# First tile of x ahead of Wv's last row, early weights split in smaller parts, and later steps reordered

**Trace summary.** The page is one execution under the profiler, slowest core; times in us unless marked ns, Lnnn a source line. Parts: engine busy times, 40 slices in busy tenths (PEclk is TensorE's granted clock), DMA queues, the critical chain, the costliest instruction groups (busy, mean ns, idle before and its releaser), DMA issues.

```text
span 322.6 us, 5016 instructions; the slowest of 8 cores (295.2 to 322.6 us)
## 1 busy us (share of the span) xinstructions
PE 313.6 (97%) x1963; PEld 202.2 (63%) x1963; DVE 246.3 (76%) x341; ACT 213.0 (66%) x360; POOL 3.7 (1%) x10
## 2 busy tenths in 40 slices
PE   8799999999999999999999999999999999987996
PEld 3244888888878577576586678667554444444655
DVE  2678698799996987777777889899859648379762
ACT  4553385699976986876876997979968345271200
POOL 0010100000000000000000000000000000000000
PEclk9988888888888888888888999999999999999999
DMA  7998688615696796884773986886969999940011
GB/s 169 316 331 275 242 301 254 205 45 95 151 257 129 217 171 108 247 189 77 245 165 90 264 198 98 249 192 138 264 185 237 158 308 240 326 174 0 2 65 67
DMA packets 43096, 60.01 MB, mean 186 GB/s; under 512 B 34752, under 2 KB 35392, under 8 KB 37824
## 3 DMA queue, kind: packets, MB, share of 16 engines
q1 hardware_dynamic: 43072, 59.68, 70.5%
HBM read 50.24 MB, written 1.05 MB: 159 GB/s over the span
## 4 chain that ended last, share of the span: by engine, by line
PE 79%; DMA 11%; ACT 4%; DVE 3%; SPq 2%; issue 1%; ACTq 0%; DVEq 0%
PE psum L846 26%; PE psum L847 26%; PE psum L848 26%; DMA raw<-w_pieces 9%; ACT w_s L390 2%; DMA raw<-wv_units 2%; DVE w_s L559 2%; SPq L325 1%; PE psum L912 1%; ACT e_s L440 1%; DVE p_s L665 0%; DVE xt_s L603 0%; ACT w_s L384 0%; SPq L305 0%; ACT e_s L429 0%
## 5 line engine op out<-in xcount | busy, mean ns | idle before, releaser
L559 DVE SCALAR_TENSOR_TENSOR w_s<-raw,w_s 128x2048 f16<-128x2048 f32 (+2 forms) x49 | 101.4, 2072 | 23.8 <-ACT w_s L390 15.4
L390 ACT ACTIVATE w_s<-raw 128x2048 f16<-128x2048 f32 x40 | 76.1, 1903 | 21.0 <-DMA raw<-w_pieces 18.1
L846 PE MATMUL psum<-xt_s,w_s 128*128 128x256 f16 x256 | 75.6, 295 | 0.0
L847 PE MATMUL psum<-xt_s,w_s 128*128 128x256 f16 x256 | 75.6, 295 | 0.0
L848 PE MATMUL psum<-xt_s,w_s 128*128 128x256 f16 x256 | 75.6, 295 | 0.0
L846 PE MATMUL psum<-w_s,o_s 128*128 128x512 f16 x128 | 49.9, 390 | 0.0
L847 PE MATMUL psum<-w_s,o_s 128*128 128x512 f16 x128 | 49.9, 390 | 0.0
L848 PE MATMUL psum<-w_s,o_s 128*128 128x512 f16 x128 | 49.9, 390 | 0.0
L440 ACT ACTIVATE e_s<-e_s,row_bias 128x256 f32<-128x256 f32 x64 | 31.5, 496 | 0.0
L647 DVE TENSOR_TENSOR e_s<-e_s,mask_t 128x1024 f32<-128x1024 f32 x16 | 19.6, 1223 | 15.4 <-ACT e_s L429 15.4
L846 PEld LDWEIGHTS psum<-xt_s,w_s 128*128 128x128 f16 x256 | 27.0, 105 | 4.9
(11 more groups left out here) (111 smaller groups left out, 480.1 us busy)
## 6 DMA issues: line engine op xcount, KB each, us to landing
raw<-w_pieces SPq DMA_DIRECT2D x40, 1024.0 KB, 9.4
raw<-wv_units SPq DMA_DIRECT2D x7, 512.0 KB, 10.3
x_s<-x SPq DMA_DIRECT2D x1, 1024.0 KB, 16.1
ctx_raw<-ctx_units SPq DMA_DIRECT2D x3, 256.0 KB, 9.8
out_x<-x_s SPq DMA_DIRECT2D x3, 256.0 KB, 2.2
ag_raw<-gate_a SPq DMA_DIRECT2D x1, 548.0 KB, 12.1
raw<-wv_units SPq DMA_DIRECT2D x2, 256.0 KB, 4.1
bt_raw<-b_up SPq DMA_DIRECT2D x1, 512.0 KB, 14.5
```

What stands on the lines that cost most here:

```text
L390: nc.scalar.activation(piece(n, 0), raw[:, n % NRAW, :], ACT.Copy, scale=WS).then_inc(w_hi, 1)
L559: nc.vector.scalar_tensor_tensor(low, src, scale, high, ALU.mult, ALU.subtract).then_inc(low_set, 1)
L846: mm(dst, st_hi, mv_hi, start=start, stop=False)
L847: mm(dst, st_hi, mv_lo, start=False, stop=False)
```

**Old kernel.**

| | before |
|---|---|
| time, median of 2 runs | 324.92 us (323.44 to 326.39) |
| the profiled execution's own time | 324.38 us |
| its span, slowest core | 322.6 us |
| spans of cores 0 to 7 | 322.5, 319.8, 295.2, 297.6, 321.3, 322.6, 320.5, 319.0 us |
| mean granted clock of cores 0 to 7 | 0.907, 0.907, 0.999, 1.000, 0.906, 0.906, 0.907, 0.907 |
| busy: TensorE, VectorE, ScalarE | 313.6, 246.3, 213.0 us |
| moved by DMA | 60.01 MB, mean 186 GB/s |

**Reference program.**

```
q = rope((layernorm(x) @ Wq).reshape(b, t, 32, 128))
k = rope((ctx @ Wk).reshape(b, t, 8, 128))
v = (ctx @ Wv).reshape(b, t, 8, 128)
logits = 30 * tanh(einsum('btkgd,bTkd->bkgtT', q, k) * 0.0884 / 30)
weights = softmax(where(mask, logits, -1e30))
attn = einsum('bkgtT,bTkd->btkgd', weights, v).reshape(b, t, 4096) @ Wo
x = x + tanh(g_xattn) * attn
# FFN on layernorm(x)
base = xf @ W_base.T + b_base
w = softmax(xf @ W_gate.T) - sigmoid(xf @ W_thr.T + b_thr) / 8      # kept where >= 0, then normalised
moe = einsum('nd,erd->ner', xf, A), weighted by w, times B, times 2
out = x + tanh(g_ffn) * (base + moe)
```

**Modification.**

- Context parts 0 and 1 are issued from ScalarE's queue in place of SyncE's. x's tile 0 is loaded ahead of Wv's last row, tile 1 after K0; the identity is a load of its own, ahead of x's tile 1, and cosine and sine come after K1.
- Rows 0, 1 and 2 of Wv are split in two halves of 512 columns each.
- K0, K1 and Q0 are split by heads (128 x 1024 each) and the layout of K and Q pieces is head by head, so that a projection of a head waits for its half alone.
- Tile 0 of x is normalised before K0's low parts; its transposes come before keys(0), those of tile 1 after the first head of K1.
- In steps 0, 2 and 3 the low part of a piece lies between K's cosine and sine products, and K's high and low parts come after the softmax weights.
- In step 4 the weighted values come ahead of the queries.
- The gates' loads and their tanh, with the threshold's bias, move from the start to steps 5 and 7.

```diff
...
+BY_HEADS = 3
...
+WV_SPLITS = tuple((c, a, a + D // 2) for c in range(3) for a in (0, D // 2)) + tuple((c, 0, D) for c in range(3, DC))
...
+VALUES_FIRST = 4
+SCALARS = 5
...
-        def split_count(n):
...
-            return n - K0 + 1
+        def split_count(n, h=HPP - 1):
...
+            k = n - K0
+            return k + min(k, BY_HEADS) * (HPP - 1) + (h + 1 if k < BY_HEADS else 1)
...
+        def head_cols(h):
+            return slice(h * DC * DH, (h + 1) * DC * DH)
...
-                    sp.wait_ge(wv_lo, CPP * (n - NRAW + 1) + 1)
+                    sp.wait_ge(wv_lo, wv_splits_through(CPP * (n - NRAW + 1) - 1, D))
...
-                sp.dma_start(ctx_raw[:, c0:c1, :], ctx_unit(ctx_units, i)).then_inc(ctx_in[i], 16)
+                if i >= 2:
+                    sp.dma_start(ctx_raw[:, c0:c1, :], ctx_unit(ctx_units, i)).then_inc(ctx_in[i], 16)
...
+                        if c == DC - 1:
+                            sp.dma_start(x_s[:, 0, :], x[:, 0, :]).then_inc(x_in[0], 16)
...
             sp.dma_start(mask_u8[:, :, :], mask_t_in).then_inc(mask_in, 16)
             load_piece(K0)
-            sp.dma_start(x_s[:, :, :], x).then_inc(x_in, 16)
-            sp.dma_start(tab[:, :], tables).then_inc(tab_in, 16)
+            sp.dma_start(ident, tables[:, 2 * S:2 * S + P]).then_inc(ident_in, 16)
+            sp.dma_start(x_s[:, 1, :], x[:, 1, :]).then_inc(x_in[1], 16)
             load_piece(K0 + 1)
-            sp.dma_start(gates[:, 0:1], g_xattn.partition_broadcast(P)).then_inc(g_in, 16)
-            sp.dma_start(gates[:, 1:2], g_ffn.partition_broadcast(P)).then_inc(g_in, 16)
+            sp.dma_start(tab[:, 0:2 * S], tables[:, 0:2 * S]).then_inc(tab_in, 16)
...
             for s in range(NS):
...
+                if s == SCALARS:
+                    sp.dma_start(gates[:, 0:1], g_xattn.partition_broadcast(P)).then_inc(g_in, 16)
+                    sp.dma_start(gates[:, 1:2], g_ffn.partition_broadcast(P)).then_inc(g_in, 16)
+                    sp.dma_start(gates[:, 6:7], b_thr.partition_broadcast(P)).then_inc(g_in, 16)
...
+            inverse_std(0)
...
             nc.gpsimd.tensor_copy(mask_t[:, :, :], mask_u8[:, :, :]).then_inc(mask_set, 1)
-            for n in range(T):
+            for n in range(1, 2 * T):
...
-            inverse_std(T)
-            inverse_std(T + 1)
...
+            for i, (c0, c1) in enumerate(CTX_PARTS[:2]):
+                act.dma_start(ctx_raw[:, c0:c1, :], ctx_unit(ctx_units, i)).then_inc(ctx_in[i], 16)
...
-            def wv_high(u):
-                c, a, b = WV_UNITS[u]
+            def wv_high(j):
+                c, a, b = WV_SPLITS[j]
...
-                act.wait_ge(wv_in[u], 16)
+                for u, (cu, first, end) in enumerate(WV_UNITS):
+                    if cu == c and first <= a < end:
+                        act.wait_ge(wv_in[u], 16)
...
+            def head_high(n, h):
+                act.wait_ge(raw_in[n % NRAW], 16 * (n // NRAW))
+                nc.scalar.activation(piece(n, 0)[:, head_cols(h)], raw[:, n % NRAW, head_cols(h)], ACT.Copy, scale=WS
+                                     ).then_inc(w_hi, 1)
...
             def v_high(i):
...
-                for u, (c, _, _) in enumerate(WV_UNITS):
+                for j, (c, _, _) in enumerate(WV_SPLITS):
...
-                        wv_high(u)
-            piece_high(K0)
+                        wv_high(j)
+            for h in range(HPP):
+                head_high(K0, h)
             v_high(0)
             v_high(1)
-            piece_high(K0 + 1)
+            xt_high(0)
+            for h in range(HPP):
+                head_high(K0 + 1, h)
             v_high(2)
             v_high(3)
-            xt_high(0)
+            for h in range(HPP):
+                head_high(PLACE["q", 0], h)
...
-            piece_high(PLACE["q", 0])
...
-            act.wait_ge(g_in, 32)
-            nc.scalar.activation(gates[:, 2:4], gates[:, 0:2], ACT.Tanh).then_inc(tanh_g, 1)
...
-                if s in K_TURN_STEPS:
-                    k_high(K_TURN_STEPS[s])
...
                     weights_high(s)
+                if s in K_TURN_STEPS:
+                    k_high(K_TURN_STEPS[s])
                 if 2 <= s < NS + 2:
...
+                if s == SCALARS + 2:
+                    act.wait_ge(g_in, 48)
+                    nc.scalar.activation(gates[:, 2:4], gates[:, 0:2], ACT.Tanh).then_inc(tanh_g, 1)
...
-            def wv_low(u):
-                c, a, b = WV_UNITS[u]
+            def wv_low(j):
+                c, a, b = WV_SPLITS[j]
...
-                dve.wait_ge(wv_hi, u + 1)
+                dve.wait_ge(wv_hi, j + 1)
...
+            def head_low(n, h):
+                dve.wait_ge(w_hi, split_count(n, h))
+                scaled_low(piece(n, 1)[:, head_cols(h)], raw[:, n % NRAW, head_cols(h)], WS, piece(n, 0)[:, head_cols(h)],
+                           w_lo)
...
             def v_low(i):
...
-            def rope(matrix, i):
+            def rope(matrix, i, parts=("cos", "sin")):
...
-                nc.vector.tensor_tensor(a, src, cos.unsqueeze(1).broadcast_to(wide), ALU.mult).then_inc(rope_a, 1)
-                nc.vector.tensor_tensor(b, b, sin.unsqueeze(1).broadcast_to(wide), ALU.mult).then_inc(rope_b, 1)
+                if u >= 2 and TURNS[u - 2][0] == "k":
+                    dve.wait_ge(k_lo, TURNS[u - 2][1] + 1)
+                if "cos" in parts:
+                    nc.vector.tensor_tensor(a, src, cos.unsqueeze(1).broadcast_to(wide), ALU.mult).then_inc(rope_a, 1)
+                if "sin" in parts:
+                    nc.vector.tensor_tensor(b, b, sin.unsqueeze(1).broadcast_to(wide), ALU.mult).then_inc(rope_b, 1)
...
                 context_low(i)
-                for u, (c, _, _) in enumerate(WV_UNITS):
+                for j, (c, _, _) in enumerate(WV_SPLITS):
...
-                        wv_low(u)
+                        if c == DC - 1:
+                            dve.wait_ge(x_in[0], 16)
+                            statistics([0])
+                        wv_low(j)
+            normalise(0)
...
-            piece_low(K0)
-            dve.wait_ge(x_in, 16)
-            statistics(range(T))
+            for h in range(HPP):
+                head_low(K0, h)
+            dve.wait_ge(x_in[1], 16)
+            statistics([1])
             v_low(0)
             v_low(1)
-            for n in range(T):
-                normalise(n)
-            piece_low(K0 + 1)
+            head_low(K0 + 1, 0)
+            normalise(1)
+            for h in range(1, HPP):
+                head_low(K0 + 1, h)
             xt_low(0)
             xt_low(1)
             v_low(2)
-            piece_low(PLACE["q", 0])
+            for h in range(HPP):
+                head_low(PLACE["q", 0], h)
             v_low(3)
...
                     q_low(s + 1)
                 if s in K_TURN_STEPS:
-                    rope("k", K_TURN_STEPS[s])
-                    rope_sum("k", K_TURN_STEPS[s])
+                    rope("k", K_TURN_STEPS[s], ["cos"])
...
+                if s in K_TURN_STEPS:
+                    rope("k", K_TURN_STEPS[s], ["sin"])
+                    rope_sum("k", K_TURN_STEPS[s])
...
                     scale_sums(s)
...
-                if s in K_TURN_STEPS:
-                    k_low(K_TURN_STEPS[s])
...
                     weights_low(s)
+                if s in K_TURN_STEPS:
+                    k_low(K_TURN_STEPS[s])
                 if 2 <= s < NS + 2:
...
+                if s == SCALARS + 2:
+                    dve.wait_ge(tanh_g, 1)
+                    nc.vector.tensor_scalar(gates[:, 4:5], gates[:, 2:3], 1.0 / (OS * WS), None, ALU.mult)
+                    nc.vector.tensor_scalar(gates[:, 5:6], gates[:, 3:4], 1.0 / WS, None, ALU.mult)
+                    nc.vector.tensor_scalar(gates[:, 7:8], gates[:, 6:7], 0.5, None, ALU.mult).then_inc(setup, 1)
...
+                pe.wait_ge(w_lo, split_count(n, h))
...
-                    pe.wait_ge(w_lo, split_count(n))
...
-                    cols = slice(c * HPP * DH + h * DH, c * HPP * DH + (h + 1) * DH)
+                    cols = slice((h * DC + c) * DH, (h * DC + c + 1) * DH)
...
             warm_up()
             values()
+            pe.wait_ge(ident_in, 16)
+            transposes(0)
...
-            pe.wait_ge(tab_in, 16)
-            transposes(0)
+            project("k", 1, ct, 0)
...
-            keys(1)
+            for h in range(1, HPP):
+                project("k", 1, ct, h)
             for s in range(2):
...
             for s in range(NS - 2):
...
+                if s == VALUES_FIRST:
+                    weighted_values(s - 2)
                 queries(s + 2, 0)
                 queries(s + 2, 1)
-                if s >= 2:
+                if s >= 2 and s != VALUES_FIRST:
...
-        return np.asarray(w).reshape(DC, P, -1, HPP * DH).transpose(2, 1, 0, 3).reshape(-1, P, PW)
+        return np.asarray(w).reshape(DC, P, -1, HPP, DH).transpose(2, 1, 3, 0, 4).reshape(-1, P, PW)
```

(20 more changed lines are left out.)

**Estimate beforehand.** TensorE bounds the kernel, busy 313.6 of 322.6 us on the slowest core. About 1.1 us from the split, some 0.4 from landing, less about 0.3 for the third row, sum to 1.2 us: 323.7 us, within 321.0 to 326.3.

**Effect.** Change in run time: -6.5%.

The kernel after takes 305.28 us (median of 11 runs, 303.54 to 325.43), the kernel before 326.33 us (10 runs, 323.20 to 326.99). The ratio is 0.9355, with a 95% interval of 0.9309 to 0.9401: 6.4% faster.

A forecast was written before the change was run, and what follows sets the result against it.

The forecast's parts named there:

- That the clock of 0.81 is part of the kernel's ground, and only TensorE's waits can move the end.: Whole kernel: TensorE works gapless from Wv's second row, at clock 0.85 then 0.81; only shortening its few waits helps.
- set nothing: On the two full-clock cores more waits go, but they end 25 us sooner and don't decide the kernel's time.
- The wait for Wv's second row shrinks, worth 1.2 us.: TensorE's 2.29 us wait before that row: split by columns, its first half is ready about 1.1 us sooner; sum 1.2 us.
- The 0.4 us for an earlier landing: Two context loads leave SyncE's queue, which may bring the landing of Wv's second row forward by some 0.4 us.
- The rest acts where TensorE has no wait, so it neither gains nor costs, and on full-clock cores more waits go.: Splits of K0, K1, Q0, x's first tile, K's rotation, step 4: no shortening on slow cores; more waits go at full clock.
- The way to the other side: a longer stretch at 0.81, 330 us.: Denser start: 35 us more at 0.81 on some core costs 6.6 us, giving 330 us; slower by over 2%: chance 0.03.

**Why the prediction was wrong.**

It forecast 323.7 us within 321.0 to 326.3 us; 305.28 us was measured. The main cause of the outcome is TensorE's granted clock. The kernel before had, in all 19 executions on one chip, one to four pairs of neighbouring cores with a low mean clock near 0.906, 44 of 76 pairs; in every trace that has such a pair this is a stretch of some 160 us at 0.81 of the full clock, and the pair takes 23 to 28 us longer than the full-clock cores. With the whole change 5 of 72 pairs had one (2 of 24 on that chip, 3 of 48 in the first timing), and 14 of 18 executions had none, at 302.95 to 306.08 us.

- **That the clock of 0.81 is part of the kernel's ground, and only TensorE's waits can move the end.** This is the step that failed. The prediction priced waits at 0 to 2.3 us and took the clock as given, though the same profile had two cores at 1.00 that ran the same instructions 25 us faster, and a clock that came back at 170 to 176 us with TensorE still busy without a gap. It said of these two cores that they "set nothing". They showed what the kernel takes when no stretch falls: with none on any pair, the kernel before took 298.85 and 299.33 us on another chip.
- **The wait for Wv's second row shrinks, worth 1.2 us.** Right in direction, too large in size. The wait was 1.1 to 2.9 us by core, and is 0 to 1.2 us after, 1.5 us less on average. But 0.65 us of that is only the first row starting later, behind warm-up matmuls that took 6.5 us on average in place of 5.9 and that the change doesn't touch. The second row itself starts 0.8 us earlier. The 0.4 us for an earlier landing doesn't show: ScalarE gets to this row at 9.6 us on average, before at 9.5. Where only the split rows and the moved loads are in the kernel, full-clock cores take 0.8 us less (295.9 in place of 296.6 us, and 295.0 in place of 295.9 on a second chip). Either way the wait is not the cause of the outcome: with 26 warm-up matmuls in place of 18 in the kernel before, it was gone, and the kernel took 322.3 us with 11 of 20 pairs slowed.
- **The rest acts where TensorE has no wait, so it neither gains nor costs, and on full-clock cores more waits go.** Wrong both ways. That TensorE had no wait there was true of slowed cores up to 46 us; near the end of the slowest one, at 287 and 292 us, it still waited for 0.8 and 1.6 us. On cores at full clock waits came in place of going: x's tile 0 ahead of Wv's last row delays K0 and K1, TensorE waits up to 3.6 us for K1, and a full-clock core takes 300.0 us in place of 296.6. The order of the loads added 2.9 us, measured on top of the split rows and moved context loads (298.8 us in place of 295.9). And these parts matter for the clock: left alone in the kernel, without the split of Wv's rows and the moved context loads, no pair lost 27 us or more any longer (0 of 28 pairs, 23 of 76 before).
- **The way to the other side: a longer stretch at 0.81, 330 us.** In no trace did the stretch get longer, it is 159 to 162 us in all 24 cores traced with one. But untraced executions had it: one of 18 of the kernel after took 351.9 us, with two pairs at a mean clock of 0.82 to 0.83, which means far more than 160 us at 0.81; whether that is one long stretch or two is not shown. The change isn't its cause, as the kernel before had one of 352.0 us too.
- **What each half does to the clock.** The stretches come in two groups: pairs that lose some 23 us (the clock falls at 11 to 17 us) and pairs that lose 27 to 28 us (it falls later, which is inferred: with TensorE held idle at 33 us these pairs paid for the hold in full, the others in part). On one chip the kernel before had 21 and 23 of 76 pairs in them. The early part of the change (split rows of Wv, context loads from ScalarE's queue) alone took 325.4 us with 2 and 10 of 24 pairs, the later parts alone 322.4 us with 6 and 0 of 28, the whole change 304.15 us. A kernel is as slow as its worst pair, so either half alone gains little: five of six and five of seven executions were still hit, with the whole change four of 18. That the later parts count is shown; that the early part does is likely, as 6 of 28 and 5 of 72 pairs differ by chance in about 1 of 15 cases.

What in the early part and in the later parts holds the clock up stays open. That the wait ahead of Wv's second row is needed to set the stretch off is refuted, one idle time of 3.9 to 7.5 us ahead of K0 in the kernel before didn't help (334.7 us, 16 of 28 pairs), and the early part together with the new order of the loads gave 5 of 20, too few to tell. Splits of K0, K1 and Q0, the transposes moved between the products, and the reordered steps 0 to 4 weren't tried one by one. On the second chip, where the kernel before was hit in 7 of 28 pairs, neither half lowered the hits (8 of 16 and 6 of 24), and the kernel after wasn't run there; the 6.4% is shown for one chip and for the first timing, whose chip isn't known.

The Trainium skill describes, in "TensorE: Matmul & The Clock Gate", Part 1, under "Seeing it yourself", a peak-current limit that takes a whole die to 13/16 of the clock and holds it while the load lasts. The traces agree on the level, 0.81; that it is this limiter no run here shows. They don't agree on the rest: pairs of cores were hit while the other pair of the die stayed at 1.00, and the clock came back after 159 to 162 us with TensorE 100% busy on both sides. The measurement decides here.

**What to carry to other kernels.**

Read the granted clock by core and by stretch before anything else: if some cores of a profile run the same program at full clock, the gap to them (here 25 us) is a term of its own, larger than any wait. When such a clock falls in some executions only, compare kernels by how many cores were hit, over many executions, and by their full-clock cores apart: here the change made full-clock cores 3.4 us slower and the kernel 21 us faster. Half of such a fix can look like no fix, since the slowest pair sets the time. And a wait that shrinks is not yet a gain: compare when the work behind it starts, as the work ahead of it may have moved later.

**What the runs showed of the hardware.**

- The granted clock of 0.81 comes in stretches, 159 to 162 us long on all 24 cores traced with one, on a pair of neighbouring cores (0-1, 2-3, 4-5, 6-7), on one to four pairs or none in the same kernel.
- It fell at 11 to 17 us in every trace that has it, both while TensorE was idle (core 6 before, at 11.1 us) and while it was busy without a gap (with 26 warm-up matmuls, at 15 to 17 us).
- Some pairs have about twice the loss: 38 to 56 us, at a mean clock of 0.82 to 0.87.
- The same kernel before was hit in 44 of 76 pairs on one chip and 7 of 28 on another.
- On core 6 of the kernel after TensorE waited from 36.0 to 39.6 us; its clock fell to 0.50 (1.2 GHz) at 38.1 us and was back at 44.9. On core 0, which waited for 2.15 us until 38.2, it was at 0.50 from 38.4 to 41.8 us. Behind waits of 1.4 and 1.8 us on core 1 and of 2.4 us on core 5 of the same execution it stayed at 1.00.
- With TensorE held idle from 33.5 to 37.4 us, a core inside its stretch at 0.81 was at 0.50 from 36.0 to about 42.8 us and came back to 0.81, not to 1.00.
